# Loading the operands of the row maxima at the start of a group instead of a group earlier, in a layer with attention and experts on one core

## The chip, the core and the metric

The kernel runs on one core of a Trainium2 chip. The metric is the device time of one execution in microseconds (us), the median of several runs. TensorE (PE) multiplies matrices, VectorE (DVE), ScalarE (ACT) and GpSimd (POOL) work on tiles, and SyncE (SP) only issues DMAs and waits here.

## What is computed

```python
qkv = x @ W_qkv.T + b_qkv                       # x: 4 x 1024 x 128, 16 heads of 8
scores = jnp.einsum('bhqd,bhkd->bhqk', Q, K) / np.sqrt(8)
attn = softmax(scores + causal)                 # causal: -inf above the diagonal
x = layernorm(x + (attn @ V) @ W_o.T + b_o)
# then, on 128-wide rows: a gated MLP plus experts picked by product keys
x = layernorm(x + mlp(x) + experts(x))
```

## The kernel before

There are three phases. The first (to about 62 us) projects x into Q and K, splits each into three bf16 parts and stores the parts in HBM (`q_scr`, `k_scr`). The second, attention, is where the change lies. The third is the feed-forward part and is left as it is.

Attention works through 16 groups of four heads (`GROUPS`, `GH`); a group is one batch entry and a quarter of its heads. For each group TensorE makes the scores twice. The first time, in 48 chunks (`max_chunk`, line 719, from `Qx` and `Kx`), VectorE takes each row's maximum from PSUM (lines 807 and 811). From the maxima VectorE makes three bf16 rows (`split_max`, lines 817 to 831, the tile `mT`), which SP stores to `m_scr` and reads back, turned, as extra rows of `Qa` (`m_rows`, lines 586 to 593). The second time (`scores`, line 751, from `Qa` and `Ka`, 24 units `e` a group) the maximum is thereby already taken off, ScalarE takes the exponential into `probs` (line 697), GpSimd zeroes the diagonal blocks, and TensorE multiplies with V (`products`, line 737). ScalarE copies the sums of one half of the tokens from PSUM to `Os` (`copy_out`, line 682), and SP stores them (`store_o`, line 612).

TensorE's order is written out by hand: in `GROUP_ORDER` an `s` is a unit of scores, an `x` one max chunk and a `p` one step of products. The max chunks run 20 ahead (`AHEAD`): in group n the first 28 `x` are chunks 20 to 47 of group n+1, and the 29th `x` (f = 28), which stands just before unit e = 12, is chunk 0 of group n+2. There TensorE waits for `xop_loaded`, the semaphore of the loads of `Qx` and `Kx` of group n+2. At the first `s` it waits for `sop_loaded` and `mrow_loaded`, that is for `Qa`, `Ka` and the rows from `m_scr`. A max chunk also waits until VectorE has read the chunk three before it (`X_SLOTS`). TensorE runs its queue strictly in this order.

The four operand tiles have two buffers each (index u). A load of one pair is `load_parts`: six DMAs of 192 KB, in turn `Qx` and `Kx` or `Qa` and `Ka` (lines 307 and 308). All of them, and the stores of `Os` and `mT`, are issued by SP on one queue, in the order in which they stand. `copy_out` of a group's second half comes at unit e = 4 of the following group, that of the first half at e = 12 of its own. VectorE and SP run a loop of two groups per turn.

Of the kernel before, what the change touches and what calls it, by code (L numbers as in the profile page):

```python
# [22 lines left out]
GROUPS = BATCH * HG  # L23
# [34 lines left out]
SPG = NU * GH  # L58
# [9 lines left out]
CPG = len(MAXC)  # L68
# [14 lines left out]
ONE = 1  # L83
# [67 lines left out]
def build(nc, x, W_qkv, b_qkv, W_o, b_o, Wg, bg, Wu, bu, Wd, bd, Wq, keys, down, up, out):  # L151
# [6 lines left out]
    with ExitStack() as ctx:  # L158
# [3 lines left out]
        def sem(name):  # L162
            return ctx.enter_context(nc.semaphore(name))
# [43 lines left out]
        xop_loaded = [sem(f"xop_loaded{u}") for u in range(2)]  # L207
        sop_loaded = [sem(f"sop_loaded{u}") for u in range(2)]
        mrow_loaded = [sem(f"mrow_loaded{u}") for u in range(2)]
        mx_ready = sem("mx_ready")  # L210
        mx_read = sem("mx_read")
# [3 lines left out]
        s_ready = sem("s_ready")  # L215
# [54 lines left out]
        def load_dens(eng, b):  # L270

            for g in range(HG):
                src = o_scr[b * HG + g].rearrange("(h r) t -> h r t", r=32)[:, DH, :].rearrange("h (k t) -> h k t", t=P)
                eng.dma_start(dn[32 * g:32 * g + 32, b, :], src).then_inc(dn_loaded, 16)

        def load_att(eng, c):

            b, u = divmod(c, 2)
            rows = o_scr[b * HG:(b + 1) * HG].rearrange("g (h r) t -> (g h) r t", r=32)
            eng.dma_start(attO[:, u, :], rows[:, 0:DH, CHUNK * u:CHUNK * (u + 1)]).then_inc(att_loaded[u], 16)  # L280
            each = r_scr[b].rearrange("(h k) t -> h (k t)", k=SEQ // P)[:, CHUNK * u:CHUNK * (u + 1)]
            eng.dma_start(rcpB[:, u, :], each.unsqueeze(1).broadcast_to([HEADS, DH, CHUNK])).then_inc(att_loaded[u], 16)
# [6 lines left out]
        Qx, Kx, Qa, Ka = [operands.enter_context(nc.sbuf_tensor(name, [P, 2, GH, SEQ], BF16))  # L289
                          for name in ("Qx", "Kx", "Qa", "Ka")]  # L290
# [5 lines left out]
        def q_part(b, u, s):  # L296
            return q_scr[bass.ds(b * HG, HG), :, s, :, CHUNK * u:CHUNK * (u + 1)].rearrange("n h d t -> (n h) d t")

        def k_part(b, u, s):
            return k_scr[bass.ds(b * HG, HG), :, s, :, CHUNK * u:CHUNK * (u + 1)].rearrange("n h d t -> (n h) d t")  # L300

        def load_parts(eng, qdst, kdst, g, done):

            rows = PARTS * DH
            for r in range(PARTS):
                src = q_scr[g, :, r:r + PARTS, :, :].rearrange("n h s d t -> (n s d) h t")
                eng.dma_start(qdst[rows * r:rows * (r + 1), :, :], src).then_inc(done, 16)
                eng.dma_start(kdst[rows * r:rows * (r + 1), :, :],
                              k_scr[g].rearrange("n h s d t -> (n s d) h t")).then_inc(done, 16)
# [4 lines left out]
        def store_parts(sp, b):  # L314
            for u in range(2):

                sp.wait_ge(p2_made, 4 * b + 2 * u + 2)
                for s in (0, 1, 3, 4):
                    sp.dma_start(q_part(b, u, s), qs[:, u, 0, s % PARTS, :]).then_inc(qk_stored[u], 16)
                for s in (0, 1):  # L320
                    sp.dma_start(k_part(b, u, s), qs[:, u, 1, s, :]).then_inc(qk_stored[u], 16)
# [245 lines left out]
        with ExitStack() as phase:  # L567
# [13 lines left out]
            with nc.Block() as block:  # L581
                @block.sync
                def _(sp):
                    def m_rows(g, u, reg):

                        sp.wait_ge(m_chain, M_STEPS * (g + 1))
                        sp.dma_start(m_scr[reg].rearrange("n p c -> (n p) c"), mT[:]).then_inc(m_stored, 16)
                        sp.wait_ge(m_stored, 16 * (g + 1))
                        src = m_scr[reg].rearrange("n (b c) (s r) -> b (n s) c r", b=4, s=PARTS)
                        for blk in range(4):  # L590
                            dst = Qa[M_ROW:M_ROW + PARTS, u, :, :].rearrange(
                                "s h (i b r) -> s b (h i) r", b=4, r=32)[:, blk]
                            sp.dma_start(dst, src[blk]).then_inc(mrow_loaded[u], 16)

                    load_parts(sp, Qx[:, 1], Kx[:, 1], bass.ds(1, 1), xop_loaded[1])

                    store_parts(sp, BATCH - 1)
                    for u in range(2):
                        sp.wait_ge(p3_made, 4 * (BATCH - 1) + 2 * u + 2 + ONE)
                        sp.dma_start(q_part(BATCH - 1, u, 2), qs[:, u, 0, 2, :]).then_inc(qk_stored[u], 16)  # L600
                        sp.dma_start(k_part(BATCH - 1, u, 2), qs[:, u, 1, 2, :]).then_inc(qk_stored[u], 16)
                    sp.wait_ge(pads_made, 5)
                    load_parts(sp, Qa[:, 0], Ka[:, 0], bass.ds(0, 1), sop_loaded[0])

                    for u in range(2):
                        sp.wait_ge(qk_stored[u], STORES * 16 * BATCH + 32 + ONE)
                        sp.wait_ge(p3_stored[u], 32 * (BATCH - 1))
                    m_rows(0, 0, bass.ds(0, 1))

                    def store_o(n, half):  # L610
                        sp.wait_ge(o_read, 2 * n + half + 1 + ONE)
                        sp.dma_start(o_scr[bass.ds(n, 1), :, CHUNK * half:CHUNK * (half + 1)].rearrange(
                            "n p t -> (n p) t"), Os[:, half, :]).then_inc(o_stored[half], 16)

                    def load_next_max(n, u):

                        sp.wait_ge(mx_read, CPG * (n - 1))
                        load_parts(sp, Qx[:, u], Kx[:, u], bass.ds(n, 1), xop_loaded[u])

                    def group(n, u, ahead):  # L620
                        sp.wait_ge(s_ready, SPG * n + ONE)
                        load_parts(sp, Qa[:, 1 - u], Ka[:, 1 - u], bass.ds(n + 1, 1), sop_loaded[1 - u])
                        store_o(n, 0)
                        m_rows(n + 1, 1 - u, bass.ds(n + 1, 1))
                        if ahead:
                            load_next_max(n + 3, 1 - u)
                        store_o(n, 1)

                    load_next_max(2, 0)
                    with sp.Fori(0, GROUPS // 2 - 2) as i:  # L630
                        for u in range(2):
                            group(2 * i + u, u, True)
                    group(GROUPS - 4, 0, True)
                    group(GROUPS - 3, 1, False)
                    group(GROUPS - 2, 0, False)

                    for half in range(2):
                        sp.wait_ge(o_stored[half], 16 * HG * (BATCH - 1) + ONE)
                    for b in range(BATCH - 1):
                        load_dens(sp, b)  # L640
                    store_o(GROUPS - 1, 0)

                    sp.wait_ge(rcp_made, 1)
                    sp.dma_start(r_scr[0:BATCH - 1].rearrange("b p t -> p b t"),
                                 dn[:, 0:BATCH - 1, :]).then_inc(rcp_stored, 16)
                    sp.wait_ge(rcp_stored, 16)
                    for c in range(2):
                        load_att(sp, c)
                    store_o(GROUPS - 1, 1)
# [628 lines left out]
```

## Time and profile before

| what | us |
|---|---|
| median of 3 runs | 864.4 (863.9 to 864.58) |
| the profiled execution | 863.9, of which 862.3 are its span |
| PE busy in the span | 742.6 (86%) |
| DVE busy | 681.9 (79%) |
| ACT busy | 567.1 (66%) |
| POOL busy | 423.5 (49%) |
| DMA traffic | 67.06 MB, 30.2% of 16 engines for the queue of SP |

Busy shares are averages over three phases with different limits. What a change in attention is worth is to be read in a single group, from when SP issues a load, when the DMA traffic ends, and where TensorE first needs the data. Times in the rows are from the start of the span.

### The profile page before, as it was taken

What the parts mean: (1) busy time and instruction counts of PE and PEld (TensorE: products, weight loads), DVE (VectorE), ACT (ScalarE), POOL (GpSimd) and SP (SyncE); (2) the same over time, 40 slices, a digit from 0 to 9 for tenths busy, and PEclk for the clock granted to TensorE, in tenths of its full rate; (3) what the DMA queues carried; (4) which work ended last, traced back from release to release, by engine and by line L of the source; (5) the groups of instructions that cost most, each with busy time, mean ns of one, the idle gap of its engine ahead of it and who ended that gap; (6) DMA issues with size and microseconds to landing.
All of it is one profiled execution on the core that took longest, in us unless ns stands there. A gap on an engine that the chain in (4) does not pass through costs nothing. (4 is left out here: it accounts for less than half of the span.)

```text
span 862.3 us, 17568 instructions
## 1 busy us (share of the span) xinstructions
PE 742.6 (86%) x4345; PEld 324.6 (38%) x4345; DVE 681.9 (79%) x2289; ACT 567.1 (66%) x926; POOL 423.5 (49%) x468
## 2 busy tenths in 40 slices
PE   6669999899898999998989998776788888887755
PEld 4342233333332333333323331232555555554345
DVE  5669999798897998997979992146788888888883
ACT  3540277566665775766667767648788897897881
POOL 8655112221122212221212222267899999999984
PEclk9865699999999999999999999988989999999997
DMA  6767534345353544463445421301001101100000
GB/s 182 218 154 192 113 70 112 80 92 131 82 119 74 129 98 98 87 137 81 104 89 123 95 54 43 92 3 52 1 0 38 37 2 37 30 9 13 1 14 25
DMA packets 58955, 67.06 MB, mean 78 GB/s; under 512 B 15488, under 2 KB 33536, under 8 KB 58880
## 3 DMA queue, kind: packets, MB, share of 16 engines
q1 hardware_dynamic: 53120, 62.35, 30.2%
q10 hardware_dynamic: 5184, 2.36, 1.0%
q0 software_dynamic: 576, 1.57, 0.6%
q14 instruction: 55, 0.45, 0.2%
q8 instruction: 20, 0.33, 0.2%
HBM read 46.73 MB, written 19.53 MB: 77 GB/s over the span
## 5 line engine op out<-in xcount | busy, mean ns | idle before, releaser
L697 ACT ACTIVATE probs<-ps 128x384 f32<-128x384 f32 (+2 forms) x384 | 292.3, 810 | 178.9 <-PE ps L751 139.1
L668 POOL TENSOR_SCALAR_AFFINE_SELECT probs<-probs 128x256 f32<-128x256 f32 x256 | 102.9, 406 | 373.6 <-ACT probs L697 371.3
L807 DVE CUSTOM_DVE_ANT_0 junk<-ps,tri 128x256 bf16<-128x256 f32 (+3 forms) x512 | 229.1, 488 | 46.4 <-PE ps L719 19.6
L719 PE MATMUL ps<-Kx,Qx 128*128 128x512 bf16 (+3 forms) x768 | 234.7, 351 | 22.4 <-DVE mx L807 14.1
L751 PE MATMUL ps<-Qa,Ka 128*128 128x512 bf16 (+3 forms) x768 | 187.9, 331 | 4.6 <-ACT probs L697 4.0
L737 PE MATMUL ps<-probs,Vg 128*9 128x512 f32 (+3 forms) x1536 | 159.3, 488 | 1.0 <-ACT Os L682 0.5
L811 DVE TENSOR_REDUCE mx<-ps 128x1 f32<-128x512 f32 x256 | 158.6, 679 | 1.8 <-PE ps L719 1.5
L719 PEld LDWEIGHTS ps<-Kx,Qx 128*128 128x128 bf16 x768 | 69.2, 98 | 217.7 <-DVE mx L807 138.1
L966 POOL TENSOR_TENSOR S<-sim 128x1024 f32<-128x1024 f32 x64 | 120.6, 1908 | 10.0 <-ACT sim L1029 5.1
L1218 DVE SCALAR_TENSOR_TENSOR A<-S,T,ps 128x511 f32<-128x511 f32 x128 | 90.2, 741 | 10.7 <-ACT ps L1040 8.8
L751 PEld LDWEIGHTS ps<-Qa,Ka 128*128 128x128 bf16 x768 | 62.3, 98 | 81.2 <-ACT probs L697 53.6
L1040 ACT ACTIVATE ps<-S,nb 128x512 f32<-128x512 f32 x128 | 82.9, 680 | 11.4 <-DVE A L1218 11.1
L944 POOL TENSOR_TENSOR A<-A 128x1022 f32<-128x1022 f32 x32 | 75.3, 2352 | 3.9 <-DVE A L1218 3.3
L1113 PE MATMUL ps<-x1T,Wu_sb 128*128 128x512 f32 x64 | 38.6, 689 | 10.2 <-ACT sim L1029 10.1
L1113 PE MATMUL ps<-x1T,Wg_sb 128*128 128x512 f32 x64 | 38.9, 694 | 9.0 <-ACT sG L1064 6.1
L1129 PE MATMUL ps<-ident,A 128*128 128x128 f32 x128 | 20.4, 283 | 29.8 <-issue 17.9
L1242 DVE SCALAR_TENSOR_TENSOR h<-ps,bgu,gate 128x512 f32<-128x512 f32 x32 | 23.9, 749 | 26.9 <-PE ps L1113 19.1
L807 DVE DVE_READ_ACCUMULATOR2_ANT mx<- 128x1 f32 x512 | 42.5, 83 | 0.0
L947 POOL TENSOR_TENSOR A<-A 128x511 f32<-128x511 f32 x32 | 41.2, 1287 | 2.5
L1106 PE MATMUL ps<-Wsim,x1T 128*128 128x512 f32 x64 | 37.5, 677 | 4.0 <-ACT x1bT L1021 2.5
L737 PEld LDWEIGHTS ps<-probs,Vg 128*9 128x9 f32 x1536 | 23.2, 89 | 46.7 <-issue 23.5
L1176 DVE MAX8 V<-sim 128x8 f32<-128x64 f32 x256 | 35.3, 211 | 5.2 <-ACT sim L1029 5.2
(115 smaller groups left out, 865.3 us busy)
## 6 DMA issues: line engine op xcount, KB each, us to landing
Qx<-q_scr SPq DMA_DIRECT2D x48, 192.0 KB
Kx<-k_scr SPq DMA_DIRECT2D x48, 192.0 KB
Qa<-q_scr SPq DMA_DIRECT2D x48, 192.0 KB
Ka<-k_scr SPq DMA_DIRECT2D x48, 192.0 KB
o_scr<-Os SPq DMA_DIRECT2D x32, 256.0 KB, 2.1
q_scr<-qs SPq DMA_DIRECT2D x34, 128.0 KB, 3.4
k_scr<-qs SPq DMA_DIRECT2D x18, 128.0 KB, 3.2
xin<-in_L_attn_x_dram ACTq DMA_DIRECT2D x8, 256.0 KB, 4.1
```

The costliest lines, as they stand in the source:

```text
L668: pool.affine_select(out=diag, in_=diag, compare_op=ALU.is_ge, fill=0.0, base=0, pattern=[[0, 2], [1, P]], channel_multiplier=-1).then_inc ...
L697: act.activation(probs[:, k % 2, hh, 0:width], ps[:, bank:bank + 2, :].rearrange("p a c -> p (a c)")[:, 0:width], ACT.Exp, scale=SM_SCALE) ...
L719: pe.matmul(ps[:, X_BANK + f % X_SLOTS, 0:c1 - c0], Qx[:, u, hh, P * i:P * (i + 1)], Kx[:, u, hh, c0:c1], start=True, stop=True).then_inc( ...
L737: mm = pe.matmul(ps[32 * hh:32 * hh + VW, O_BANK, q0 - CHUNK * half:q0 - CHUNK * half + w], Vg[:, u, j, hh, :], probs[:, k % 2, hh, off:of ...
L751: mm = pe.matmul(ps[:, bank, off % CHUNK:off % CHUNK + w], Ka[:, u, hh, P * j:P * (j + 1)], Qa[:, u, hh, q0:q0 + w], start=True, stop=True)
L807: dve.tensor_tensor_reduce(out=junk[:, f % 4, 0:w], in0=src, in1=tri[:, CHUNK - w:CHUNK], scale=1.0, scalar=-BIG, op0=ALU.add, op1=ALU.max ...
L811: dve.tensor_reduce(mx[:, hh, i, 0:1], src, AX.X, ALU.max).then_inc(mx_read, 1)
L944: pool.tensor_tensor(A[:, t, 0:2, 0:NEXP - 1], A[:, t, 0:2, 0:NEXP - 1], A[:, t, 2:4, 0:NEXP - 1], ALU.add).then_inc(picked, 1)
L966: pool.tensor_tensor(S[:, t, 2 * g:2 * g + 2, :].rearrange("p h (x y) -> p h x y", x=XIN), heads[:, 0, :, 0:XIN].unsqueeze(3).broadcast_to ...
L1040: act.activation(ps[:, E_BANK + k % 2, :], S[:, t, hd, :], ACT.Exp, bias=nb[:, c % 2, j:j + 1]).then_inc(e_ready, 1)
L1113: pe.matmul(ring((what, c, f)), w[:, tiles(f)], x1T[:, c % 2, :], start=True, stop=True).then_inc(ring_ready, 1)
L1218: dve.scalar_tensor_tensor(out=A[:, t, hd, 0:NEXP - 1], in0=S[:, t, hd, 0:NEXP - 1], scalar=T[:, c % 2, j, KPH - 1:KPH], in1=bank, op0=ALU ...
```

## The change

In group n, SP used to wait for the maxima of group n+1 and load `Qx` and `Kx` of group n+3, behind `m_rows` and ahead of the store of the second half of `Os`. Now it loads `Qx` and `Kx` of group n+2 as the first thing of group n, ahead of `Qa` and `Ka` of group n+1. The loads of group 2 keep their place. Those of groups 3 to 15 move behind one more store of `Os` each, that of the second half of group n-1. The loop has seven turns of two groups instead of six, and group 14 stands alone behind it.

```diff
-                    def load_next_max(n, u):
-
-                        sp.wait_ge(mx_read, CPG * (n - 1))
-                        load_parts(sp, Qx[:, u], Kx[:, u], bass.ds(n, 1), xop_loaded[u])
-
-                    def group(n, u, ahead):
-                        sp.wait_ge(s_ready, SPG * n + ONE)
-                        load_parts(sp, Qa[:, 1 - u], Ka[:, 1 - u], bass.ds(n + 1, 1), sop_loaded[1 - u])
+                    def group(n, u, last):
+                        if last < 1:
+
+                            sp.wait_ge(mx_read, CPG * (n + 1))
+                            load_parts(sp, Qx[:, u], Kx[:, u], bass.ds(n + 2, 1), xop_loaded[u])
+                        if last < 2:
+
+                            sp.wait_ge(s_ready, SPG * n + ONE)
+                            load_parts(sp, Qa[:, 1 - u], Ka[:, 1 - u], bass.ds(n + 1, 1), sop_loaded[1 - u])
                         store_o(n, 0)
-                        m_rows(n + 1, 1 - u, bass.ds(n + 1, 1))
-                        if ahead:
-                            load_next_max(n + 3, 1 - u)
+                        if last < 2:
+                            m_rows(n + 1, 1 - u, bass.ds(n + 1, 1))
                         store_o(n, 1)
 
-                    load_next_max(2, 0)
-                    with sp.Fori(0, GROUPS // 2 - 2) as i:
+                    with sp.Fori(0, GROUPS // 2 - 1) as i:
                         for u in range(2):
-                            group(2 * i + u, u, True)
-                    group(GROUPS - 4, 0, True)
-                    group(GROUPS - 3, 1, False)
-                    group(GROUPS - 2, 0, False)
+                            group(2 * i + u, u, 0)
+                    group(GROUPS - 2, 0, 1)
```

SP's queue inside the loop, before: the second group of a turn, from the last of the rows of maxima. The names are the tiles written and read.

```order
L593 DMA Qa<-m_scr 3x32x32
L617 REGISTER_ALU
L307 ISA [waits mx_read]
L307 DMA Qx<-q_scr 24x4x1024
...
L308 DMA Kx<-k_scr 24x4x1024
L611 REGISTER_ALU
L612 ISA [waits o_read]
L612 DMA o_scr<-Os 128x512
L630 REGISTER_ALU
L630 COMPARE_AND_BRANCH
```

SP's queue inside the loop, now: from the last of the rows of maxima of a turn's first group into its second group.

```order
L593 DMA Qa<-m_scr 3x32x32
L611 REGISTER_ALU
L612 ISA [waits o_read]
L612 DMA o_scr<-Os 128x512
L618 REGISTER_ALU
L307 ISA [waits mx_read]
L307 DMA Qx<-q_scr 24x4x1024
...
L308 DMA Kx<-k_scr 24x4x1024
L622 ISA
L307 DMA Qa<-q_scr 24x4x1024 [waits s_ready]
```

The six loads of `Qx` and `Kx` have moved from ahead of the wait for `o_read` to behind it, and stand directly ahead of the six of `Qa` and `Ka`, so that twelve loads are issued together. The order of TensorE, VectorE, ScalarE and GpSimd is the same in both kernels.

## Rows read from the trace of the kernel before

**Rows 1.** Busy time by stretch: length, engines, TensorE's clock, DMA share, GB/s

```profile
200.00:250.00 50.00, 47.55 (x330) 15.73 (x326) 43.47 (x144) 33.34 (x45) 11.25 (x28) 1.00 0.42 94
```

**Rows 2.** TensorE's waits from 100 to 500 us: total, times, longest

```profile
PE ps L719 <- DVE mx L807: 14.1, 6, 3.1
```

**Rows 3.** Timeline of SP's issues, group 5 (an odd one): start, duration, line

```profile
250.31 0.38 SPq L612 DMA_DIRECT2D o_scr<-Os  x1
250.97 0.30 SPq L307 DMA_DIRECT2D Qa<-q_scr  x1
...
253.24 0.32 SPq L308 DMA_DIRECT2D Ka<-k_scr  x1
258.93 0.38 SPq L612 DMA_DIRECT2D o_scr<-Os  x1
260.01 0.37 SPq L587 DMA_DIRECT2D m_scr<-mT  x1
261.52 1.62 SPq L593 DMA_DIRECT2D Qa<-m_scr  x4
263.40 0.30 SPq L307 DMA_DIRECT2D Qx<-q_scr  x1
```

**Rows 4.** Timeline of TensorE, the same group and the start of the next

```profile
257.52 0.66 PE L719 MATMUL ps<-Kx,Qx 128*128 128x128 bf16 x3
...
271.82 0.55 PE L751 MATMUL ps<-Qa,Ka 128*128 128x512 bf16 x2
```

**Rows 5.** Timeline of SP, ahead of group 0 and in group 6 (even)

```profile
91.49 0.33 SPq L307 DMA_DIRECT2D Qx<-q_scr  x1
...
281.89 0.30 SPq L307 DMA_DIRECT2D Qa<-q_scr  x1
```

**Rows 6.** Timeline of TensorE in group 6 and at the start of group 7

```profile
288.05 0.66 PE L719 MATMUL ps<-Kx,Qx 128*128 128x128 bf16 x3
...
302.18 0.55 PE L751 MATMUL ps<-Qa,Ka 128*128 128x512 bf16 x2
```

**Rows 7.** Busy time by stretch, where DMA traffic (last two columns) ends

```profile
107.00:108.00 1.00, 1.00 (x11) 0.29 (x10) 1.00 (x5) 0.49 (x1) 0.21 (x1) 1.00 0.11 25
...
271.00:272.00 1.00, 1.00 (x9) 0.11 (x2) 1.00 (x2) 0.00 (x0) 0.51 (x2) 1.00 0.65 119
272.00:273.00 1.00, 1.00 (x13) 0.41 (x11) 0.09 (x1) 0.00 (x0) 0.00 (x0) 1.00 0.10 16
```

**Rows 8.** Timeline of VectorE in group 5: chunks 0 to 3 and the last four

```profile
259.64 2.45 DVE L811 TENSOR_REDUCE mx<-ps 128x1 f32<-128x512 f32 x4
...
269.61 2.48 DVE L811 TENSOR_REDUCE mx<-ps 128x1 f32<-128x512 f32 x4
```

**Rows 9.** Timeline of VectorE, first instruction behind each loop turn, idle time in brackets

```profile
158.25 0.42 DVE L807 CUSTOM_DVE_ANT_0 junk<-ps,tri 128x256 bf16<-128x256 f32 x1 [3.79 <-issue]
217.34 0.42 DVE L807 CUSTOM_DVE_ANT_0 junk<-ps,tri 128x256 bf16<-128x256 f32 x1 [2.81 <-issue]
275.50 0.43 DVE L807 CUSTOM_DVE_ANT_0 junk<-ps,tri 128x256 bf16<-128x256 f32 x1 [3.41 <-issue]
332.88 0.43 DVE L807 CUSTOM_DVE_ANT_0 junk<-ps,tri 128x256 bf16<-128x256 f32 x1 [2.63 <-issue]
390.79 0.42 DVE L807 CUSTOM_DVE_ANT_0 junk<-ps,tri 128x256 bf16<-128x256 f32 x1 [3.16 <-issue]
450.29 0.42 DVE L807 CUSTOM_DVE_ANT_0 junk<-ps,tri 128x256 bf16<-128x256 f32 x1 [3.41 <-issue]
```

**Rows 10.** Timeline of TensorE behind three of those turns, idle time in brackets

```profile
158.74 0.90 PE L719 MATMUL ps<-Kx,Qx 128*128 128x256 bf16 x2 [3.08 <-DVE mx L807]
...
275.99 0.73 PE L719 MATMUL ps<-Kx,Qx 128*128 128x256 bf16 x2 [2.53 <-DVE mx L807]
...
391.28 0.95 PE L719 MATMUL ps<-Kx,Qx 128*128 128x256 bf16 x2 [2.29 <-DVE mx L807]
```

**Rows 11.** Busy time by stretch: the clock (third number from the right) behind 158.74

```profile
159.00:160.00 1.00, 0.94 (x4) 0.47 (x4) 1.00 (x7) 0.00 (x0) 0.00 (x0) 0.59 0.00 0
```

## The prediction

> **What bounds the kernel now.** I read the busy times by stretch first, to find the phase and its limit. In attention TensorE is busy for 47.55 of 50 us, VectorE for 43.47, and the DMA engines for 0.42 of the time [rows 1]. So TensorE's queue sets the pace, VectorE is close behind it, and the DMAs have room on average. The waits of TensorE come next. Between 100 and 500 us there is only one sizeable kind, six waits of together 14.1 us for VectorE [rows 2]; none is for a DMA. These six are the loop turns of VectorE, where it stands idle 2.63 to 3.79 us for "issue" [rows 9] and TensorE, three chunks ahead, runs into it [rows 10]. Taking each idle time off the distance to the turn before (217.34 - 158.25 - 2.81, and so on), two groups take 54.75 us three times, and 56.28 and 56.09 in the turns that begin at 158.25 and 390.79. In exactly those, TensorE came back at a lower granted clock: its first matmuls behind the wait took 0.90 and 0.95 us instead of 0.73 [rows 10], and the clock between 159 and 160 us was 0.59 on average, a mixture of 2.4 and 1.2 GHz [rows 11]. Such a fall costs 1.3 to 1.5 us.
>
> Third comes the timeline of SP beside that of TensorE, for what the change turns on: how long a load has between issue and need. Before, the load of Qx and Kx is issued in the middle of a group (263.40, [rows 3]) and needed in the middle of the next (288.2). It has some 25 us and takes under 9, so it costs nothing now.
>
> **The moved load.** Now it is issued behind the store of Os that today stands at 250.31, in the place where Qa and Ka are issued today: at 250.97 in the odd group [rows 3], at 281.89 in the even one, where SP's loop branch lies in between [rows 5]. The added wait for the maxima of group n+1 is over by then: they are complete ahead of m_rows of the group before. TensorE needs the data at its 29th max chunk. That chunk lies in the piece that starts at 257.52 (three chunks, the first of them the last of group n+1), so at about 257.7 [rows 4], and at 288.2 in the even group [rows 6]. The time allowed is 6.7 us in odd groups and 6.3 in even ones.
>
> How long does it take? A load of six DMAs first issued at 263.40 keeps the engines busy until 272.1: the share is 0.65 in the last microsecond before 272 and 0.10 in the one behind it [rows 3, 7]. That is 8.7 us. The other bound is the pair ahead of group 0, the same twelve loads that the change makes the rule: first issued at 91.49 and over between 107 and 108, at a share of 0.11 [rows 5, 7]. That is 16.1 us for twelve, 8.1 for the first six if they are served in order. To this comes 0 to 0.3 us until TensorE moves. I take 8.6 in all. TensorE then stands for 8.6 - 6.7 = 1.9 us in odd groups and 8.6 - 6.3 = 2.3 in even ones. This does not mend itself when the groups get longer, as both the store and the 29th chunk lie in the same group and the stall comes after the issue.
>
> By the Trainium skill, "DMA: Bandwidth & Descriptors", section "Anatomy of one DMA", a DMA costs about 2.0 us plus its bytes at 436 GB/s; for 1.18 MB (six times 192 KB) that gives 4.7 us as an estimate, and the stall would not exist. The rows speak against it here: 8.7 us for the same six [rows 3, 7].
>
> What of the stall stays? TensorE is in order, so units e = 12 onward, the exponentials and the products all wait with it. Only VectorE has something to do: it makes split_max first and begins chunk 0 at 259.64, 1.9 us after TensorE made it [rows 4, 8]. With the stall it begins about 0.5 us after TensorE. From there VectorE needs 12.45 us to its loop turn (259.64 to 269.61 + 2.48 = 272.09), while TensorE needs about 13. So VectorE is less far behind at the end of the group. Its turn, which sets the pace at the end of odd groups, then comes some 1.4 us later instead of 1.9. At the end of even groups there is no such wait, and I keep 2.1 of 2.3, with 0.2 for small waits of TensorE for free slots. Groups 1, 3, ... 13 are seven odd ones, 2 to 12 six even ones; group 0 keeps its load where it was. The sum is 7 x 1.4 + 6 x 2.1 = **22.4 us**.
>
> **The end of the groups.** Today the Qx traffic ends at the loop turn of VectorE: it is over at 272.1, and VectorE reached the turn at 275.50 - 3.41 = 272.09. Afterwards nothing large is in flight there. The idle time at the turn, 2.63 to 3.79 us with a mean of 3.20 [rows 9], may be longer because instructions are fetched through the same engines. With the engines free I take the shortest, 2.63: six times 0.57 is **-3.4 us**; the bounds are -3.4 and 0. The Trainium skill, "Runtime: NRT & Kernel Launch", section "Instruction fetch mechanics", says that a taken branch to a page not held makes the engine fetch it by DMA first; only the rows' spread bears on what traffic adds to that.
>
> **The clock.** Two of six idle times of TensorE, of 1.8 to 3.1 us, were followed by a fall today (3.08 and 2.29), while 2.53 had none [rows 10]. The thirteen new stalls, of about 2 us, are of that size. I take a fall in four of them, 4 x 1.45 = 5.8 us (bounds none and eight, 11.6). The two of today should go, since the waits at the turn shrink by 0.6 us through VectorE and by 0.5 through TensorE's later arrival: -2.9. Together **+2.9 us**.
>
> **Qa, Ka and the rows of maxima.** These now queue behind the Qx load. From 250.97 the twelve are over at +16.1 = 267.1, the store of Os first issued at 258.93 adds about 1, mT lands 0.3 later (268.4), and SP wakes 0.3 later and issues the rows from m_scr. Issuing the four takes 1.62 us, and the last one lands some 1.2 later if it takes what mT's store does (1.5 us from its issue at 260.01 to the next step at 261.52). That makes 2.8, so 271.5 against a need at 271.82 plus the stall, 273.7. In the even group it is 302.4 against 302.18 + 2.3 = 304.5 [rows 3, 4, 6]. Both have some 2 us left, so they cost nothing; but the cover is the stall itself. SP waits at m_stored for about 8 us instead of 1.1, and behind it stands only the store of Os at the next group's e = 4, later than that.
>
> **Sum.** 22.4 - 3.4 + 2.9 = +21.9 us on the profiled execution's 863.9 us is 885.8. The median of the runs was 0.5 higher, so I forecast **886 us**, 2.5% slower.
>
> **Rivals.** (a) *The load is there in time.* It needs six loads to take less than 6.3 us, as the page's fit has it. Then there is no stall, the turns get shorter by 3.4 us and the two falls go: 863.9 - 3.4 - 2.9 = 858 us, faster. If the turns don't shorten, the kernel is as fast as before, 864. Against it stand both measured loads, 8.1 and 8.7. Chances 0.05 for faster and 0.03 for no change. (b) *VectorE sets the pace.* If its 12.45 us behind chunk 0 were the limit, only what exceeds its 1.4 us of slack would be paid: 7 x 0.5 + 6 x 0.9 = 8.9, less 3.4 at the turns, 869 us. For it: 43.47 of 50 us busy; against it: TensorE has more, and does not wait for VectorE within a group for any time worth a row. Chance 0.06. (c) *The rows of maxima come late.* If the twelve loads and the store take 3.5 us longer than worked out (reads for loads and writes of Os share the engines), TensorE waits a second time, at the first unit of the next group, for 1.3 us in each of thirteen groups: +17, 903 us. Chance 0.11. (d) *The forecast's own case* has 0.75.
>
> **How the numbers follow.** The low end of the forecast takes 8.2 us for a load (13 x 0.4 less), no new fall (-5.8): 863.9 + 21.9 - 5.2 - 5.8 = 875. The high end takes 9.0 (+5.2), no gain at the turns (+3.4) and six falls (+2.9): 897. The range is widened to 870 and 902, which takes in part of (b) and of (c) and leaves out about 2 in 10. A measurement of this kernel tells some 0.2% from no change, 1.7 us. Faster 0.05, within 0.2% 0.03, slower 0.92.
>
> **What would show it.** Right: in the waits of TensorE a new row at line 719 for a DMA into Qx or Kx, thirteen times and about 2 us long, longer in even groups by 0.4; twelve loads in a row on SP; traffic over some 5 us ahead of VectorE's turns, with idle times there near 2.6; two groups taking about 58 us without the turn; three to five stretches of half clock behind a stall. A wait at line 751 for the rows from m_scr would be case (c). No waits at line 719 would show (a), and waits of 2 us with groups hardly longer would show (b). The prediction is wrong if a load takes another time when twelve are queued than when six are, or if the clock falls behind nearly every stall.

## The result and the profile after

| | median us | runs | profiled execution |
|---|---|---|---|
| before | 864.15 | 862.96 to 864.58 | 863.9 (span 862.3) |
| changed | 914.05 | 906.65 to 917.9 | 907.97 (span 906.4) |

The ratio is 1.057, with a 95% interval of 1.050 to 1.064. The direction and the mechanism were as forecast, the size was not: 886 us was predicted, with 902 as the upper end. The changed kernel also spreads more from run to run than the old one. Its slowest run, 917.9 us, had a mean granted clock of 0.914, its fastest, 906.65 us, one of 0.930.

The waits of TensorE in the changed kernel, from 100 to 540 us (total us, times, longest), answer to [rows 2]:

```profile
PE ps L716 <- DMA Kx<-k_scr: 40.9, 13, 4.4
PE ps L716 <- DVE mx L804: 6.7, 6, 1.2
PE ps L716 <- DVE mx L808: 0.2, 1, 0.2
```

A new row has come, thirteen waits for the load of Kx, 3.15 us in the mean where 2.1 were forecast. The old row, the six waits at VectorE's turns, has fallen from 14.1 to 6.7 us.

Busy time from 200 to 250 us, against [rows 1]:

```profile
200.00:250.00 50.00, 42.30 (x280) 14.21 (x278) 38.02 (x135) 30.01 (x39) 7.68 (x19) 0.97 0.52 112
```

All engines do less in the same stretch, while the DMA share has risen. This is a stretch waiting for data, though the DMA engines are busy only half of the time.

SP's issues in group 5, against [rows 3]:

```profile
262.56 0.38 SPq L612 DMA_DIRECT2D o_scr<-Os  x1
263.20 0.30 SPq L307 DMA_DIRECT2D Qx<-q_scr  x1
...
265.98 0.30 SPq L307 DMA_DIRECT2D Qa<-q_scr  x1
...
271.15 0.38 SPq L612 DMA_DIRECT2D o_scr<-Os  x1
272.12 0.37 SPq L587 DMA_DIRECT2D m_scr<-mT  x1
280.54 1.63 SPq L593 DMA_DIRECT2D Qa<-m_scr  x4
```

and TensorE in the same group, against [rows 4]:

```profile
269.76 0.23 PE L716 MATMUL ps<-Kx,Qx 128*128 128x128 bf16 x1
272.50 0.60 PE L716 MATMUL ps<-Kx,Qx 128*128 128x512 bf16 x2 [2.50 <-DMA Kx<-k_scr]
```

The piece that used to hold three max chunks in a row is cut behind the last chunk of group 6. Chunk 0 of group 7 follows after 2.50 us. From the first issue, 263.20, to TensorE's return, 272.50, it is 9.3 us. Over all thirteen groups, from 133.55 to 143.04 in the first to 523.05 to 532.52 in the last, the mean is 9.7 us and the range 9.3 to 10.7. The rows of maxima are issued at 280.54, still in time for the next group: no wait stands at line 748 for them.

VectorE's first instruction behind each loop turn, against [rows 9]:

```profile
159.31 0.42 DVE L804 CUSTOM_DVE_ANT_0 junk<-ps,tri 128x256 bf16<-128x256 f32 x1 [1.88 <-issue]
...
224.66 0.42 DVE L804 CUSTOM_DVE_ANT_0 junk<-ps,tri 128x256 bf16<-128x256 f32 x1 [2.09 <-issue]
...
288.79 0.42 DVE L804 CUSTOM_DVE_ANT_0 junk<-ps,tri 128x256 bf16<-128x256 f32 x1 [1.92 <-issue]
```

The six idle times are now 1.82 to 2.09 us, a mean of 1.96 instead of 3.20, and so below the shortest seen before.

Four of the thirteen returns of TensorE:

```profile
176.45 1.03 PE L716 MATMUL ps<-Kx,Qx 128*128 128x512 bf16 x2 [4.37 <-DMA Kx<-k_scr]
...
208.19 0.60 PE L716 MATMUL ps<-Kx,Qx 128*128 128x512 bf16 x2 [2.70 <-DMA Kx<-k_scr]
...
336.75 1.03 PE L716 MATMUL ps<-Kx,Qx 128*128 128x512 bf16 x2 [2.87 <-DMA Kx<-k_scr]
...
532.52 0.60 PE L716 MATMUL ps<-Kx,Qx 128*128 128x512 bf16 x2 [2.67 <-DMA Kx<-k_scr]
```

The same two matmuls take 1.03 us where the clock has fallen to 1.2 GHz and 0.60 where not. In two groups the fall comes only just behind them, as here behind the return at 304.62 (the third number from the right is the granted clock):

```profile
304.00:305.00 1.00, 0.38 (x2) 0.29 (x3) 0.00 (x0) 0.00 (x0) 0.00 (x0) 1.00 0.93 207
305.00:306.00 1.00, 1.00 (x6) 0.45 (x4) 0.96 (x2) 0.31 (x1) 0.00 (x0) 0.78 0.82 158
```

In the granted clock of the trace seven of the thirteen stalls are followed by such a fall; the two falls at the old turns are gone.

So the time can be counted up. From the first to the last unit of scores attention took 453.3 us before (98.6 to 551.9) and takes 494.8 now (99.0 to 593.8), 41.5 more. The waits for the load make +40.9. The waits at the turns make -7.2 (14.1 to 6.9). Five more falls of the clock, at the 1.3 to 1.5 us read before the change, make about +7. The sum is 40.7. Of the 44.1 us by which the span grew, 2.6 lie outside attention, and no run looked into these.

### The profile page after: what moved, and what is told of

The parts are those of the page before. It is cut to its first block and busy times, and to the rows that moved or that the text cites. A ratio compares the mean times of both kernels' runs of the same rounds, so it can differ in the third digit from the quotient of the medians.

```text
span 906.4 us, 17620 instructions
## 1 busy us (share of the span) xinstructions
PE 755.0 (83%) x4345; PEld 330.6 (36%) x4345; DVE 685.1 (76%) x2289; ACT 567.9 (63%) x926; POOL 424.3 (47%) x468
## 5 line engine op out<-in xcount | busy, mean ns | idle before, releaser
L716 PE MATMUL ps<-Kx,Qx 128*128 128x512 bf16 (+3 forms) x768 | 236.7, 352 | 56.2 <-DMA Kx<-k_scr 40.9
L748 PE MATMUL ps<-Qa,Ka 128*128 128x512 bf16 (+3 forms) x768 | 191.7, 336 | 4.6 <-ACT probs L694 4.0
L1037 ACT ACTIVATE ps<-S,nb 128x512 f32<-128x512 f32 x128 | 82.9, 679 | 12.0 <-DVE A L1215 11.7
L1126 PE MATMUL ps<-ident,A 128*128 128x128 f32 x128 | 20.8, 287 | 27.2 <-issue 17.3
```

What stands on the lines that cost most here:

```text
L716: pe.matmul(ps[:, X_BANK + f % X_SLOTS, 0:c1 - c0], Qx[:, u, hh, P * i:P * (i + 1)], Kx[:, u, hh, c0:c1], start=True, stop=True).then_inc( ...
L748: mm = pe.matmul(ps[:, bank, off % CHUNK:off % CHUNK + w], Ka[:, u, hh, P * j:P * (j + 1)], Qa[:, u, hh, q0:q0 + w], start=True, stop=True)
L1037: act.activation(ps[:, E_BANK + k % 2, :], S[:, t, hd, :], ACT.Exp, bias=nb[:, c % 2, j:j + 1]).then_inc(e_ready, 1)
```

## The experiments

All ratios are to runs of the kernel before on the same chip.

### Six loads alone in the queue

```diff
                         if last < 1:
                             sp.wait_ge(mx_read, CPG * (n + 1))
                             load_parts(sp, Qx[:, u], Kx[:, u], bass.ds(n + 2, 1), xop_loaded[u])
-                        if last < 2:
-                            sp.wait_ge(s_ready, SPG * n + ONE)
-                            load_parts(sp, Qa[:, 1 - u], Ka[:, 1 - u], bass.ds(n + 1, 1), sop_loaded[1 - u])
                         store_o(n, 0)
                         if last < 2:
                             m_rows(n + 1, 1 - u, bass.ds(n + 1, 1))
+                            sp.wait_ge(s_ready, SPG * n + ONE)
+                            load_parts(sp, Qa[:, 1 - u], Ka[:, 1 - u], bass.ds(n + 1, 1), sop_loaded[1 - u])
```

> The changed kernel, but Qa and Ka of the next group are loaded behind the rows of maxima, so that the six loads of Qx and Kx are alone in the queue. Theory Q (the six loads queued behind slow down the first six): from the first issue to TensorE's return 8.8 us instead of the mean 9.7, thirteen waits of 2.3 us in the mean instead of 3.15, together about 30. Theory L (a load takes 9.7 us until TensorE moves, whatever stands behind it): the thirteen waits stay at 41 in total. Theory T (load traffic that runs until VectorE's loop turn lengthens its idle time there): as traffic of Qa and Ka now reaches the turn again, the idle times go back from about 1.96 us to about 3.2. Time with Q and T about 899, with L and T about 915, with Q and no T about 891.

Measured: 917.2 us, ratio 1.060 (1.058 to 1.062). TensorE's waits over attention:

```profile
PE ps L714 <- DMA Kx<-k_scr: 39.6, 13, 3.7
...
PE ps L746 <- DMA Ka<-k_scr: 4.9, 2, 3.8
```

The thirteen waits are as long as in the changed kernel. Theory L holds: the load takes its time alone, too. Group 5 shows where it goes. SP issued the first of the six at 268.04, TensorE returned at 277.31, 9.3 us later, and the traffic was over before that (busy time by stretch, second number from the right the DMA share):

```profile
268.04 0.30 SPq L307 DMA_DIRECT2D Qx<-q_scr  x1
...
277.31 1.03 PE L714 MATMUL ps<-Kx,Qx 128*128 128x512 bf16 x2 [2.48 <-DMA Kx<-k_scr]
```

```profile
275.00:276.00 1.00, 0.00 (x0) 0.00 (x0) 0.86 (x6) 0.83 (x2) 0.00 (x0) 1.00 0.78 145
276.00:277.00 1.00, 0.00 (x0) 0.00 (x0) 0.63 (x3) 0.00 (x0) 0.00 (x0) 0.91 0.17 53
```

The share falls at about 276.1, that is 8.1 us after the issue, and another 1.2 us pass until TensorE moves, where the prediction had allowed 0 to 0.3. In four more groups of this run (loads first issued at 202.59, 398.37, 462.46 and 528.00) the traffic is over 8.1 to 8.6 us after the issue, and TensorE moves 1.1 to 1.2 us later; in the others the next store runs into the end of the load, and it can't be told. The idle time at the turns was 1.8 to 1.9 us. That says nothing against theory T, as the stalls had moved the turn behind the end of the traffic of Qa and Ka. That the time came near the 915 of "L and T" is luck: the turns stayed short, and two waits for Ka (4.9 us) and ten falls of the clock instead of seven made up for it.

### A load of four DMAs

```diff
-        def load_parts(eng, qdst, kdst, g, done):
+        def load_parts(eng, qdst, kdst, g, done, parts=PARTS):
...
-            for r in range(PARTS):
+            for r in range(parts):
...
-                            load_parts(sp, Qx[:, u], Kx[:, u], bass.ds(n + 2, 1), xop_loaded[u])
+                            load_parts(sp, Qx[:, u], Kx[:, u], bass.ds(n + 2, 1), xop_loaded[u], 2)
```

> The changed kernel with four DMAs for Qx and Kx instead of six: rows 48 to 71 of both are never loaded, so the maxima are made from a part of the products. It measures what of the 9.7 us from first issue to TensorE's return goes with the bytes. Theory F (about 7.1 us of traffic for six and a fixed 2.6 for start, landing and TensorE's return): 7.3 us, thirteen waits of 0.8 in the mean, together about 10 us, 864. Theory P (all proportional): 6.5 us, hardly any wait, 854. If the clock and not the waits made up the loss, the time would be well above either.

The other two loads of Qx and Kx, ahead of the loop, and the count that TensorE waits for are changed alike.

Measured: 869.1 us, ratio 1.0035 (1.0003 to 1.0066). In the group whose load was first issued at 283.91, TensorE was back at 291.41, and in the one before from 253.50 to 261.34, so 7.5 to 7.8 us. Over all eleven groups with a wait the mean is 7.7 us instead of 9.7 (7.3 to 7.8, and once 9.2). Each DMA of 192 KB is then worth 1.0 us ((9.7 - 7.7) / 2), and by these two sizes some 3.7 us of a load do not go with its size (7.7 - 4 x 1.0). That is theory F, with 1.1 us more in its fixed part. Issue, return, and TensorE's waits:

```profile
283.91 0.30 SPq L307 DMA_DIRECT2D Qx<-q_scr  x1
...
291.41 0.60 PE L716 MATMUL ps<-Kx,Qx 128*128 128x512 bf16 x2 [1.11 <-DMA Kx<-k_scr]
```

```profile
PE ps L716 <- DMA Kx<-k_scr: 12.5, 11, 2.9
```

With the stalls down from 40.9 to 12.5 us and one fall of the clock behind them, the loss is down to 5 us. This kernel leaves out a third of these loads everywhere, so its time is not that of a kernel which does the whole work.

### The needed load behind another six

The changed kernel with the two `load_parts` of a group in the other order, Qa and Ka first.

> The changed kernel with the two loads swapped: Qa and Ka first, then Qx and Kx, so that the load that TensorE needs first is behind another six. The theory that TensorE's stall is paid in full and no other engine recovers it: from the first issue to TensorE's return some 17 us instead of 9.7, thirteen waits of about 10.5 us, 137 together instead of 41, a fall of the clock behind each (+9): about 1013. If VectorE's slack recovered part of it as the prediction had it: up to 0.5 us a group less, 1007. If longer groups give the load time back: well below 1000.

Measured: 1018.8 us, ratio 1.178 (1.172 to 1.184).

```profile
PE ps L716 <- DMA Kx<-k_scr: 135.0, 13, 11.3
PE ps L716 <- DVE mx L804: 7.0, 6, 1.4
```

The waits were forecast at 137. The span grew by 154.4 us against the kernel before, 26.5 more than the 135.0 of waits less 7.1 at the turns. So nothing of a stall is recovered by anyone. What comes on top is put down to the clock, which was low at all thirteen returns of TensorE: some 2 us for each, more than the 1.3 to 1.5 of the falls read before the change.

### A gap behind the turn

The kernel before, with its load of Qx and Kx in the old place, but held until the next group has begun:

```diff
                     def load_next_max(n, u):
-                        sp.wait_ge(mx_read, CPG * (n - 1))
+                        if isinstance(n, int) and n == 2:
+                            sp.wait_ge(mx_read, CPG)
+                        else:
+                            sp.wait_ge(s_ready, SPG * (n - 2) + 2 + ONE)
                         load_parts(sp, Qx[:, u], Kx[:, u], bass.ds(n, 1), xop_loaded[u])
```

> The kernel before, but the load of Qx and Kx waits until TensorE has made the second unit of scores of the next group, just behind VectorE's loop turn, and still comes ahead of the store of the second half of Os. It is issued some 4 us earlier in the group than in the changed kernel. Theory of the stall (issue to need is what counts): 11 us until need, no wait of TensorE for it. Theory T: no load traffic at the turn, so six idle times of about 1.96 us instead of 3.2, and no falls of the clock there: 864 - 7.4 - 2.9 = 854. If T is wrong and the shorter turns came from the stalls: turns at 3.2 and 864.

Measured: 852.5 us, ratio 0.985 (0.983 to 0.987), faster than both kernels. The load is issued 10.9 us ahead of its need. The second line below is a piece of three max chunks, of which the second, at about 282.4, is chunk 0:

```profile
271.50 0.30 SPq L307 DMA_DIRECT2D Qx<-q_scr  x1
...
282.27 0.66 PE L722 MATMUL ps<-Kx,Qx 128*128 128x128 bf16 x3
```

There is no wait for a load in it, and of the waits at the turns TensorE has this left:

```profile
PE ps L722 <- DVE mx L810: 5.9, 6, 1.2
```

VectorE's own idle time there, from its waits:

```profile
DVE junk L810 <- issue: 11.0, 6, 1.9
```

That is 1.83 us a turn. Two groups, from 156.55 to 213.13 less 1.81 of idle time, take 54.77 us, as the undisturbed ones did before, and behind the start of attention the clock does not fall until its end. Short turns therefore do not come from stalls. They come from the traffic being gone.

### The same wait, three units later

The gap kernel with `5` in place of `2`.

> The gap kernel with the load of Qx and Kx waiting for the fifth unit of scores instead of the second, so that it is issued some 2 to 3 us later but still ahead of the store of Os. In the gap kernel 10.9 us lie between its issue and the first matmul that needs it (271.50 to about 282.4). If 9.7 us from issue to TensorE's return is right, the margin is 1.2 us and this kernel goes past it: waits of 1 to 2 us at line 722 in thirteen groups, 13 to 25 us together: 865 to 880. If the load takes only the 8.6 us of the prediction, next to none: 853 to 857. Turns short in both cases.

Measured: 880.6 us, ratio 1.018 (1.015 to 1.020).

```profile
PE ps L722 <- DMA Kx<-k_scr: 19.9, 12, 3.2
```

In one of the twelve groups:

```profile
253.23 0.30 SPq L307 DMA_DIRECT2D Qx<-q_scr  x1
...
263.93 0.60 PE L722 MATMUL ps<-Kx,Qx 128*128 128x512 bf16 x2 [2.21 <-DMA Kx<-k_scr]
```

The issue moved from 10.9 us ahead of the need to 8.5 (263.93 - 2.21 - 253.23, and the same in the other eleven), and the waits came back, 1.7 us in the mean. A load of 8.6 us would have left waits of 0.1. From first issue to return it was 9.3 to 11.7 us here, 10.2 in the mean, so even somewhat more than in the changed kernel. The time is at the upper end of what was expected; four falls of the clock in attention come on top of the waits. Measured beside each other on one chip, the wait for the second unit gains 11 us and that for the fifth loses 16.

### The traffic past the turn

The kernel before, its load in the old place, held for the 19th unit of the group it is issued in:

```diff
-                        sp.wait_ge(mx_read, CPG * (n - 1))
+                        if isinstance(n, int) and n == 2:
+                            sp.wait_ge(mx_read, CPG)
+                        else:
+                            sp.wait_ge(s_ready, SPG * (n - 3) + 19 + ONE)
```

> The kernel before, but the load of Qx and Kx, there where it always stood, waits for the 19th unit of scores of its group, so that it is issued about 3 us later and its traffic runs about 3 us past VectorE's loop turn. It still lands 15 us ahead of its need. Theory T (what VectorE fetches at the turn waits until the load traffic has drained): the six idle times grow with the traffic, from about 3.2 us to 6 or 6.5, TensorE waits behind them, the clock falls behind all six: 864 + 6 x 3 + 4 x 1.45 = 888. Theory N (the idle time has nothing to do with the loads): 3.2 us and 864 as before. No wait of TensorE for a load by either.

Measured: 880.6 us, ratio 1.017 (1.012 to 1.022). VectorE's timeline:

```profile
221.16 0.42 DVE L810 CUSTOM_DVE_ANT_0 junk<-ps,tri 128x256 bf16<-128x256 f32 x1 [5.02 <-issue]
...
282.97 0.42 DVE L810 CUSTOM_DVE_ANT_0 junk<-ps,tri 128x256 bf16<-128x256 f32 x1 [4.97 <-issue]
```

and the DMA share around the second of them:

```profile
279.00:280.00 1.00, 0.38 (x8) 0.00 (x0) 0.00 (x0) 0.47 (x1) 0.00 (x0) 1.00 0.71 131
280.00:281.00 1.00, 0.00 (x0) 0.00 (x0) 0.00 (x0) 0.44 (x1) 0.41 (x1) 1.00 0.09 23
```

VectorE reached the turn at 282.97 - 4.97 = 278.00, the traffic ended at about 280.1, and VectorE went on 2.9 us after that. No load was waited for. The traffic ran only 2 us past the turn instead of the 3 expected, and the six idle times were 4.8 to 5.3 us instead of 6 to 6.5, hence 881 and not 888. The clock fell at all six turns, whose waits of TensorE had grown to 4.0 to 4.4 us.

### Max chunks 14 ahead instead of 20, with and without the change

`AHEAD = 14` in the changed kernel, which gives the load 5 us more, and in the kernel before as the control.

> The changed kernel with max chunks running 14 ahead instead of 20: TensorE needs Qx and Kx of group n+2 six chunks, about 5 us, later. Theory of the stall: 6.5 + 5.2 = 11.7 us until need against 9.7 taken, so no wait but for an odd one, turns still short: about 855. The rows of maxima are made about 5 us later and queue behind twelve loads; they would land about 27 us into a group of 27.4, so a wait at the first unit of scores is possible, up to 1 us a group (up to 868).

> The kernel before with max chunks running 14 ahead, the control for the run above: no wait for a load, loads of Qx and Kx issued 5 us later, with their traffic now across VectorE's turn. All theories: 864 within 3; by theory T the turns stay at 3.2 us or get longer.

Measured: 883.5 us with the change, ratio 1.021 (1.018 to 1.023), and 916.9 us without it, ratio 1.060 (1.056 to 1.063). I had expected neither. The waits for Kx are gone in the first, as the stall theory says, and for the rows of maxima there are only two waits, of 1.4 us together. Both kernels seem to pay for the smaller lead, which no theory had: VectorE waits for max chunks some 50 us in each, against 21 in the kernel before, and in the first TensorE waits 13.5 us in 56 small pieces for VectorE to free a slot. What else makes up the 883.5 was not traced. But the control also pays at its turns. Its row of TensorE's waits, and one of VectorE's turns:

```profile
PE ps L719 <- DVE mx L807: 35.9, 6, 6.4
```

```profile
295.12 0.56 DVE L807 CUSTOM_DVE_ANT_0 junk<-ps,tri 128x384 bf16<-128x384 f32 x1 [6.83 <-issue]
```

In the control the load is issued at 283.49, VectorE turns at 288.29, and the traffic ends at about 291.6. In the changed kernel with this lead a turn looks like this:

```profile
281.19 0.56 DVE L804 CUSTOM_DVE_ANT_0 junk<-ps,tri 128x384 bf16<-128x384 f32 x1 [2.79 <-issue]
```

The five idle times at turns in this kernel are 2.8 to 2.9 us, and so not as short as expected. Only thin traffic (a share of 0.1 to 0.2) runs before them, and it ends 0.4 us or more ahead, in two of them over 1 us ahead, with no difference in length. So theory T does not explain why they are longer than 2 us; that stays open. With this lead the very edit that costs 50 us in the kernel as it stands is worth 33 us (883.5 against 916.9), since it takes the load traffic off the turn and makes TensorE wait for no load of Qx and Kx.

### Four groups a turn

The gap kernel with VectorE's loop as `Fori(0, GROUPS // 4 - 1)` over four groups, and groups 12 and 13 written out behind it.

> The gap kernel with VectorE's loop holding four groups a turn, so that it branches back twice instead of six times. Theory T: the remaining 1.8 us belong to the branch itself; two idle times of about 1.8 us are left, TensorE's waits at turns fall from 5.9 to about 2 us: 852.5 - 4 = 848.5. If the idle times come from the length of the code and not from the branch, six are left and the time stays at 852.5.

Measured: 850.6 us, ratio 0.983 (0.978 to 0.988). Two turns are left:

```profile
212.03 0.42 DVE L810 CUSTOM_DVE_ANT_0 junk<-ps,tri 128x256 bf16<-128x256 f32 x1 [1.88 <-issue]
...
324.56 0.42 DVE L810 CUSTOM_DVE_ANT_0 junk<-ps,tri 128x256 bf16<-128x256 f32 x1 [1.96 <-issue]
```

So the idle time belongs to the branch and not to the length of the code. The gap kernel had run on another chip, so both were run again side by side:

> The kernel with the gap and four groups a turn again, in five rounds beside the gap kernel, to tell the two apart. By theory T four turns fewer, each of which TensorE paid with about 1 us: 2 to 4 us faster than the gap kernel, 849 to 851. No difference would say that the remaining idle time at a turn was hidden.

> The gap kernel again, beside the kernel with four groups a turn in the same call: 852.5 as in its first three rounds, no wait for a load, six turns of 1.8 us.

Measured: 849.1 us with four groups a turn, ratio 0.982 (0.980 to 0.985), and 853.5 us for the gap kernel, ratio 0.986 (0.984 to 0.988). On one chip the two were 4.4 us apart, with intervals that just overlap. The first time, each against the kernel before on its own chip, they were only 0.2% apart. So four groups a turn are probably faster, by about what was forecast, but it is not shown beyond the noise. Against the kernel before, either is a gain of 1.4 to 1.8%.

## Why the prediction was wrong in size

**What bounds the kernel, and where the wait would arise**: right. Thirteen waits at the 29th chunk, in groups 1 to 13, all for the load. The swapped loads and the wait moved by three units show that the time from issue to need decides.

**How long the load takes**: this is the step that failed most. The prediction took 8.6 us in all, by the end of the traffic (8.1 to 8.7 us) and 0 to 0.3 us until TensorE moves. The traffic was right: 8.1 to 8.6 us in the run with six loads alone. What was missed is the 1.1 to 1.2 us behind it, until the loads have counted as landed and TensorE has started. With 9.7 instead of 8.6, the thirteen waits are 40.9 us instead of 27.1, which is 13.8 us of the error. The rows had no landing time for these loads, and I set a small number where a bound was due. The landing of the store of mT, 1.5 us for 24 KB from issue to SP's next step [rows 3], was a hint that the end of a DMA costs something. The 4.7 us that the Trainium skill, "DMA: Bandwidth & Descriptors", section "Anatomy of one DMA", gives for these bytes, by a fit made for DMAs issued from GpSimd (these are issued by SP), is further off in the same direction. Of the two signs of being wrong that the prediction named neither came: with six in the queue a load takes as long as with twelve, and seven falls are not nearly thirteen. The step that failed was not among them.

**What of the stall stays**: wrong, 4.7 us of the error. VectorE was to recover 0.5 us in odd groups and TensorE 0.2 in even ones. In the changed kernel VectorE reached the turn at 288.79 - 1.92 = 286.87, 14.37 us after TensorE's return at 272.50. Before, it was 272.09 - 257.7 = 14.4. Nothing was recovered. VectorE begins 1.9 us behind TensorE at chunk 0 but has caught up well ahead of the turn, as a row of VectorE's timeline in the kernel before shows, which was not among those the prediction rested on:

```profile
269.13 0.56 DVE L807 CUSTOM_DVE_ANT_0 junk<-ps,tri 128x384 bf16<-128x384 f32 x1 [0.43 <-PE ps L719]
```

It waits for TensorE there, just before the last four chunks. So its lag at the start was slack, and TensorE alone sets the time to the turn.

**The turns**: the direction was right, the size half. The gain was 7.2 us of TensorE's waits instead of 3.4, since the shortest idle time seen before, 2.63 us, was not the undisturbed one; that is 1.8 to 2.1.

**The clock**: the two old falls went, but seven came instead of four. The cost of each was about right, so this is some 4 us of the error. With stalls of 9 us and more (swapped loads) every one had its fall, and so did all six of 4.0 to 4.4 (traffic past the turn). That the count rose because the stalls were 3.15 us and not 2.1 is likely but not shown, as length alone does not decide it: behind the stall of 3.34 us that ended at 502.16 in the changed kernel the clock stayed high, and behind one of 1.53 us (381.68, the wait three units later) it fell.

**Qa, Ka and the rows of maxima**: right, there was no wait for them in the changed kernel. The rows of maxima were issued 17.3 us behind the first load (280.54 - 263.20), where the prediction's sum has 17.7.

The three mis-sized costs (13.8, 4.7 and 4) less 3.8 at the turns make 18.7 of the 22.2 us between the 21.9 forecast and the 44.1 by which the span grew. 2.6 lie outside attention. The median lies 6 us above the profiled execution, in line with the lower mean clock of the slower runs.

Of the rivals, (a) and (b) fell: there were stalls, and VectorE recovered nothing. Of (c) there was no sign. No rival had the load itself dearer than forecast, and the upper end of the range had it at 9.0. It should have had a case of its own, since every microsecond on it counts thirteen times.

## What to carry to other kernels

Before an issue is moved closer to its need, find the time from the first issue to the consumer's first instruction, not to the end of the traffic; here 1.2 us lay between, and over thirteen stalls that made up most of 14 us. A stall in an in-order engine that sets the pace is paid in full unless a row shows an engine that is behind to the very end of the period. Look also at what a transfer meets where it runs: a load that nobody waits for cost this kernel 12 us, because its traffic ended at a loop branch, and one wait on SP moved it off.

## What was not expected of the hardware

The idle time of VectorE at a loop branch depends on bulk DMA traffic of another queue. It is 1.8 to 2.1 us with no traffic at the branch (gap kernel, changed kernel), 2.6 to 3.8 when the traffic ends there (before), 4.8 to 5.3 when it runs some 2 us past, and 6.8 to 7.3 when it runs over 3 us past (control with 14 ahead). Within the kernel before it goes the same way: 3.79 us at the turn where the traffic ran 0.3 us past, 2.63 and 2.81 where it ended 0.3 to 0.5 us ahead. In all of these VectorE goes on 2.9 to 3.6 us after the traffic has ended. One kernel does not fit: the changed one with 14 ahead has idle times of 2.8 to 2.9 us, though no bulk load is in flight at its turns.

The DMA share in steps of 0.2 us (second number from the right) shows a short burst by itself, first in the kernel before, then in the control with 14 ahead:

```profile
272.20:272.40 0.20, 0.20 (x4) 0.18 (x2) 0.00 (x0) 0.00 (x0) 0.00 (x0) 1.00 0.00 0
272.40:272.60 0.20, 0.20 (x3) 0.02 (x1) 0.00 (x0) 0.00 (x0) 0.00 (x0) 1.00 0.32 41
```

```profile
292.00:292.20 0.20, 0.00 (x0) 0.00 (x0) 0.00 (x0) 0.00 (x0) 0.00 (x0) 1.00 0.00 0
292.20:292.40 0.20, 0.00 (x0) 0.00 (x0) 0.00 (x0) 0.00 (x0) 0.00 (x0) 1.00 0.32 41
```

It comes some 0.5 us behind the end of the loads (272.1 and about 291.6) and 2.9 us ahead of VectorE's next instruction (275.50 and 295.12), both times. In the gap kernel a burst half as large (0.15) stands between 267.6 and 267.8, just ahead of the turn at 267.90. By the Trainium skill, "Runtime: NRT & Kernel Launch", section "Instruction fetch mechanics", a taken branch to a page not held makes the engine fetch it by DMA. The runs agree with that: a loop of four groups a turn has two idle times instead of six, and each has such a burst near it. That the burst is this fetch, and that it has to wait until a queue full of loads has drained, is how these rows are read here; no run tried which part of it waits where.
